# A graph network on one core: attention's shares in PSUM, the sort's comparisons in two halves

**Trace summary.** One profiled execution on the slowest core, in us unless ns is written; L12 is line 12 of the kernel. 1 busy time (PEld: TensorE's weight loads), 2 busy tenths in 40 slices (PEclk: granted clock), 3 DMA queues, 4 the chain that ended last, 5 costly groups with the idle time before them and its releaser, 6 DMA issues. The chain is left out here.

```text
span 19083.9 us, 329500 instructions
## 1 busy us (share of the span) xinstructions
PE 12160.6 (64%) x75855; PEld 10269.6 (54%) x75857; DVE 12690.1 (66%) x29056; ACT 8611.7 (45%) x17507; POOL 11382.2 (60%) x10898
## 2 busy tenths in 40 slices
PE   1344333344444444454448888888878888888887
PEld 0343333344444444444435555555568888888887
DVE  7734444532322222222239999899989999999999
ACT  5522222222233333333217888788845555555554
POOL 4877777777577777777720000000058888888887
PEclk9999999999666666666659999999989999999998
DMA  2123223222211111111443333233322222222223
GB/s 66 13 27 42 39 35 42 33 26 16 17 16 16 16 16 16 16 16 16 15 22 108 105 105 105 91 105 105 105 47 45 45 45 45 45 45 45 45 45 41
DMA packets 2093194, 878.89 MB, mean 46 GB/s; under 512 B 1776184, under 2 KB 1887385, under 8 KB 2089371
## 3 DMA queue, kind: packets, MB, share of 16 engines
q1 hardware_dynamic: 1304906, 568.58, 11.5%
q0 software_dynamic: 321792, 237.88, 10.4%
q10 hardware_dynamic: 466260, 70.16, 2.4%
HBM read 815.65 MB, written 59.70 MB: 46 GB/s over the span
## 5 line engine op out<-in xcount | busy, mean ns | idle before, releaser
L2838 POOL DMA_INDIRECT conv_far<-conv_rows x3232 | 3066.3, 949 | 2859.5 <-DMA tile_ends<-ends_by_src,window_of_tile 2012.1
L2172 POOL DMA_INDIRECT att_far_all<-far_rows_of_nodes,att_ends x3520 | 3648.3, 1036 | 1264.8 <-issue 1066.7
L843 POOL DMA_INDIRECT weighted_far<-in_x_dram,weighted_rows x3232 | 3507.4, 1085 | 996.8 <-issue 985.0
L1096 PE MATMUL weighted_total<-weighted_message,weighted_hot 128*128 128x33 f32 x6464 | 1544.3, 404 | 2767.6 <-ACT weighted_message L1148 2700.6
L1657 PE MATMUL hop_sums_ps<-hop_hots,place_i 128*96 128x512 bf16 x11904 | 2827.7, 380 | 385.8 <-issue 380.6
L1096 PEld LDWEIGHTS weighted_total<-weighted_message,weighted_hot 128*128 128x128 f32 x6464 | 1439.7, 328 | 2832.3 <-issue 2831.9
L2959 PE MATMUL conv_radial_a<-radial,conv_hidden 128*128 128x256 f32 x6464 | 2663.7, 498 | 374.4 <-DVE conv_products_b L3097 300.7
L1583 DVE TENSOR_SCALAR hop_hots<-hop_wide_iota,hop_nodes 128x512 bf16<-128x512 f16 x10416 | 2841.9, 335 | 2.3 <-PE hop_sums_ps L1657 2.3
L2418 DVE TENSOR_TENSOR att_p_local<-att_ends,first_node_by_src 128x8 bf16<-128x8 int32 x440 | 74.7, 170 | 3406.4 <-DMA att_far_all<-far_rows_of_nodes,att_ends 3406.4
L1657 PEld LDWEIGHTS hop_sums_ps<-hop_hots,place_i 128*96 128x96 bf16 x11904 | 1344.0, 123 | 1383.4 <-issue 472.8
L2959 PEld LDWEIGHTS conv_radial_a<-radial,conv_hidden 128*128 128x128 f32 x6464 | 1803.2, 327 | 436.8 <-issue 426.6
(11 more groups left out here) (347 smaller groups left out, 22643.8 us busy)
## 6 DMA issues: line engine op xcount, KB each, us to landing
hop_line<-sources_of_tiles SPq DMA_DIRECT2D x744, 512.0 KB
conv_weights<-weight_by_group SPq DMA_DIRECT2D x808, 128.0 KB
att_far_all<-far_rows_of_nodes,att_ends POOLq DMA_INDIRECT x3520, 2.4
weighted_far<-in_x_dram,weighted_rows POOLq DMA_INDIRECT x3232, 2.4
conv_rows<-edges_by_dst SPq DMA_DIRECT2D x3232, 4.0 KB
conv_far<-conv_rows POOLq DMA_INDIRECT x3232
codes<-codes ACTq DMA_DIRECT2D x14, 2048.0 KB
codes<-codes ACTq DMA_DIRECT2D x56, 512.0 KB, 5.7
```

Source lines behind the costliest of these rows:

```text
L843: pool.indirect_dma_start(far[s][:, j, :], None, table, bass.IndirectOffsetOnAxis(ap=rows[s][:, j, 0:1].bitcast(I32), axis=0)).then_inc(ga ...
L1096: last = pe.matmul(total[:].rearrange("p n c -> p (n c)")[:, bass.ds(at[s % SLOTS * HALVES + j // COLUMNS], width)], hot[b][:, j, :], mess ...
L2172: pool.indirect_dma_start(far[s][:, j, :], None, k.far_dram, bass.IndirectOffsetOnAxis(ap=ends[s][:, j, 1:2], axis=0)).then_inc(gathered[s ...
L2838: pool.indirect_dma_start(far[s][:, j, :], None, k.conv_dram, bass.IndirectOffsetOnAxis(ap=rows[s][:, j, 0:1].bitcast(I32), axis=0)).then_ ...
```

**Old kernel.**

- time, median of 3 runs: 19093.74 us (19085.31 to 19103.71)
- the profiled execution's own time, and its span: 19085.67 us, 19083.9 us
- busy: VectorE, TensorE, GpSimd, ScalarE: 12690.1, 12160.6, 11382.2, 8611.7 us
- gathers of the weighted sum (L843): count, busy, mean, median: 3232, 3507.4 us, 1085 ns, 944 ns
- idle ahead of them, by what ended it: issue 985.0 us, DMA weighted_rows 11.8 us
- gathers of attention (L2172): count, busy, mean, median: 3520, 3648.3 us, 1036 ns, 944 ns
- idle ahead of them, by what ended it: issue 1066.7 us, DMA att_ends 198.2 us
- VectorE's wait for attention's gathers (at L2418): 3406.4 us
- minima and maxima of the sort (L887, L888): 190 each, median 2282 and 2285 ns
- an operation over 1024 values of the sort's buffers (L982): 1226 ns
- attention's message product (L2446): 440, median 1259 ns
- attention's one-hot (L2424): mean 686 ns

**Task.**

```python
# layer 0: weighted sum over the edges, by destination
msg = norm[:, None] * x[src]
agg = segment_sum(msg, dst, n)
...
# layer 1: attention with 4 heads; here src owns the segment, dst is the far end
e = leaky_relu(a_src[:, src] + a_dst[:, dst] + fc_b[0], 0.2)
seg_max = segment_max(e.T, src, n)
e = exp(e - seg_max.T[:, src])
seg_sum = segment_sum(e.T, src, n)
att = e / seg_sum.T[:, src]
msg = att[:, :, None] * hp[:, dst, :]
agg = vmap(lambda m: segment_sum(m, src, n))(msg)
out = agg.mean(axis=0) + bias
```

**Change tried.** Attention: ScalarE writes the shares into free columns of the PSUM bank that holds the pair's terms, and the message product reads them there. TensorE writes that bank again once the message product has read it; the semaphore that told of the terms having been read is gone. Sort: each comparison is issued as two halves, so that a minimum and a maximum over 2048 values become two of each over 1024.

```diff
 def compare(bit, source, target):
     pairs, out = (c[:].rearrange("p (a c b) -> p a c b", c=2, b=1 << bit) for c in (source, target))
     order.wait()
-    order.step(dve.tensor_tensor(out[:, :, 0, :], pairs[:, :, 0, :], pairs[:, :, 1, :], ALU.min))
-    order.step(dve.tensor_tensor(out[:, :, 1, :], pairs[:, :, 0, :], pairs[:, :, 1, :], ALU.max))
+    for half in range(2):
+        if bit < SLOT_BITS - 1:
+            n = WIDTH >> (bit + 2)
+            low, high, least, most = (t[:, half * n:(half + 1) * n, c, :]
+                                      for t in (pairs, out) for c in range(2))
+        else:
+            n = WIDTH // 4
+            low, high, least, most = (t[:, :, c, half * n:(half + 1) * n]
+                                      for t in (pairs, out) for c in range(2))
+        order.step(dve.tensor_tensor(least, low, high, ALU.min))
+        order.step(dve.tensor_tensor(most, low, high, ALU.max))
...
-        p_share = sb("p_share", [P, 2 * PER, HEADS], F32, 2)
+        share = sb("share", [P, PER, HEADS], F32, 2)
...
-        share = [b[:, 0:PER] for b in p_share]
...
+        def share_pair(q):
+            return terms_pair(q)[:, :, 4 * HEADS:5 * HEADS]
...
 def messages(i, q):
     dve.wait_ge(p_share_ready[q % 2], nth(i, q))
     dve.tensor_tensor(
         message_pair(q).rearrange("p j (h w) -> p j h w", h=HEADS),
         spread(far_pair(q)[:, :, :, 0:W].rearrange("p g j w -> p (g j) w"), 2, HEADS),
-        spread(p_share[q % 2][:], 3, W), ALU.mult).then_inc(p_message_ready[q % 2], 1)
+        spread(share_pair(q), 3, W), ALU.mult).then_inc(p_message_ready[q % 2], 1)
...
     wait(n_less)
-    dve.sem_inc(p_terms_read[q % 2], 1)
     cap_scores(q)
...
 def spread_terms(i, q, first):
     if not (first and q < 2):
-        pe.wait_ge(p_terms_read[q % 2], nth(i, q) - 1)
+        pe.wait_ge(p_message_ready[q % 2], nth(i, q) - 1)
...
 def exponents(i, q):
     act.wait_ge(p_score_ready[q % 2], nth(i, q))
-    act.activation(p_share[q % 2][:], p_score[q % 2][:, 1], ACT.Exp).then_inc(p_share_ready[q % 2], 1)
+    act.activation(share_pair(q), p_score[q % 2][:, 1], ACT.Exp).then_inc(p_share_ready[q % 2], 1)
```

More of the change, by code:

```diff
@@ L2142, in terms_pair @@
             return bank.rearrange("p (j n) -> p j n", j=2 * PER)
-        p_hot_ready, p_terms_spread, p_terms_read = (sem(n, 2) for n in (
-            "p_hot_ready", "p_terms_spread", "p_terms_read"))
+        def share_pair(q):
+            return terms_pair(q)[:, :, 4 * HEADS:5 * HEADS]
+        p_hot_ready, p_terms_spread = (sem(n, 2) for n in ("p_hot_ready", "p_terms_spread"))
         p_score_ready, p_share_ready, p_message_ready = (sem(n, 2) for n in (
```

**Effect.** Faster: a run takes 2.7% less time than it did.

The changed kernel takes 18571.18 us (median of 4 runs, 18564.3 to 18574.4) against 19097.73 us before: ratio 0.9725, 95% interval 0.9708 to 0.9741. The profiled execution's span is 18571.4 us. That is some 527 us less.

A forecast was written before the change was run, and what follows sets the result against it. The prediction took GpSimd's gathers to bound both stages: 19,094 less 245 (attention) and 150 (sort) gave 18,699 us, and the chance of an earlier request made 18,685 us likeliest, range 18,550 to 18,800.

The forecast's parts named there:

- GpSimd sets the end of both stages: Weighted sum and attention: GpSimd issues gathers one after another, 0.30 us between them, and VectorE mostly waits for their data.
- A gather is held to the end of the VectorE instruction then running, and let in between two: Weighted sum's comparisons: a gather starting within one ends 0.82 us after the end of the VectorE instruction then running.
- The shares in PSUM, as second operand, free the gathers: Attention: with its shares in PSUM, the message product should stop holding gathers, which it held by 1.03 us.
- strongest way to slower: Share as second operand still holds GpSimd, and four instructions let nobody in between: 38 us slower, 19,135 us; slower's chance 0.02.
- TensorE's new wait costs nothing: Attention: TensorE's new wait is met already, since the node sums ahead of it wait for the same message.
- Attention is worth about 245 us: Attention: the product has three quarters of the 324 us excess, about 245 us; the 0.69 us one-hot stays.
- squared lengths: Attention: the 324 us excess is split between product and one-hot by their squared lengths, 1.26 to 0.69.
- A comparison loses 2.1 to 2.6 us before, some 1.65 after: Sort: halving each of 190 comparisons cuts what gathers lose in it, gaining about 150 us.
- That leaves some 1.65 us: Sort: loss left per halved comparison, a gain of 0.5 to 0.95 us for each of 190.
- The next request comes just past the second end and waits for the third: Halved comparison, instructions of some 1.15 us: a gather enters at the first end; the next asks 1.25 us later.
- VectorE's added time per comparison is hidden: Sort: the 0.2 us that halving adds to VectorE's time per comparison is hidden.

The follow-up runs named there:

- six kernels: Kernel before (19097.73 us); changed kernel (18571.18); changed kernel with shares in SBUF (18892.28), one-hot behind message product (18648.94), comparisons in four (18401.86) or three pieces (18561.94).

**Why the prediction was right.**

Main cause of the 527 us: GpSimd's gathers are the bound of two stages, and VectorE instructions that read both operands from SBUF hold a gather until they end. Attention's message product stopped holding gathers when its shares moved to PSUM (321 us: with the shares alone put back to SBUF the kernel took 18892 us instead of 18571), and the halved comparisons let gathers in more often (204 us: that kernel, whose comparisons are halved, against 19097 us before). The prediction named both mechanisms and gave 18,685 us in a range of 18,550 to 18,800; the measured 18571 lies 21 us above its lower end because both gains were larger: 317 and 204 us of gathers' time, where it had 245 and 150. The mechanism was right and two terms of the sum were about a quarter too small; the width of the range covered them.

- **GpSimd sets the end of both stages.** Right: its busy time fell by 520.6 us and the span by 512.5, while the rest of the span stayed the same to 0.4 us.
- **A gather is held to the end of the VectorE instruction then running, and let in between two.** Right: with halved comparisons gathers end 0.81 us after the first and the third instruction's end. In all six kernels, gathers held by comparisons, products and one-hots end 0.80 to 0.84 us after such an end. The Trainium skill ("SBUF — State Buffer", section "Who interferes with whom") says that a VectorE instruction with two SBUF inputs contends with a GpSimd instruction that reads SBUF, and that one with at most one SBUF input does not, as long as it is outside what the page calls 2-port perf modes. The trace agrees: 1.97 us for a gather in the product before, 0.95 us after.
- **The shares in PSUM, as second operand, free the gathers.** Right. The prediction's strongest way to slower was that a second operand in PSUM would not help; with only the shares put back in SBUF the kernel took 321 us more, so it does help. (The price given there, 38 us on 19,094, comes to 19,132 us, not 19,135.)
- **TensorE's new wait costs nothing.** Right as far as the end goes: with it attention's gathers have a mean of 946 ns, against 944 for one that nothing holds.
- **Attention is worth about 245 us, since the one-hot keeps a quarter of the 324 us excess.** Mis-sized: 317 us of gathers' time went, and 8 us of excess stayed. The step that failed took the excess as shared out by chance, by the squared lengths of product and one-hot. Put down to the instruction that held the gather, in the kernel before it was 310 us on the product (362 gathers) and 17 on the one-hot (63 gathers). The place is not left to chance: VectorE's work on a pair starts when the pair's last gather has landed, and gathers follow each other every 1.25 us, so in most pairs the one-hot falls between two requests. With the one-hot moved behind the product, it held a gather in 364 of the 440 pairs and the kernel took 78 us more; so it does hold, and its price is set by its place.
- **A comparison loses 2.1 to 2.6 us before, some 1.65 after; gain about 150 us.** The first figure was right, the second too high: gathers that start in one of the 190 comparisons lost 423 us before, 2.22 each, and 221 after, 1.16 each. That is 202 of the 204 us by which the stage's gathers became shorter. "That leaves some 1.65 us" failed. It comes to a first wait of half an instruction, some 0.6 us, in every comparison. In places there is one (0.68 and 1.02 us lost at 326 us), but in 151 of the 190 only a single gather is held, by 1.02 us: the others ask before the comparison or just as an instruction starts and go first, as here after the change:

```profile
1464.15 1.22 DVE L896 TENSOR_TENSOR codes<-codes 128x1024 f32<-128x1024 f32 x1
1465.28 1.25 DVE L897 TENSOR_TENSOR codes<-codes 128x1024 f32<-128x1024 f32 x1
1466.45 1.21 DVE L896 TENSOR_TENSOR codes<-codes 128x1024 f32<-128x1024 f32 x1
...
1464.02 0.94 POOL L843 DMA_INDIRECT weighted_far<-in_x_dram,weighted_rows  x1 [0.30 <-issue]
1465.27 0.94 POOL L843 DMA_INDIRECT weighted_far<-in_x_dram,weighted_rows  x1 [0.30 <-issue]
1466.52 1.96 POOL L843 DMA_INDIRECT weighted_far<-in_x_dram,weighted_rows  x1 [0.30 <-issue]
```

- **The next request comes just past the second end and waits for the third.** Right for two pieces: 1.02 us lost at 328.06 and at 1466.52. The third instruction had started 0.07 us ahead of the request in both places. How near that was to getting in is shown by comparisons in four pieces: there the gather starts within some 0.02 us of an instruction's start, gets in, and the kernel takes 18402 us, 169 us less than with two.
- **VectorE's added time per comparison is hidden.** Right, and more so: a comparison takes VectorE 4.64 us after against 4.48 before, and 4.98 in four pieces, with which the stage is 175 us shorter still.

**What to carry to other kernels.**

Where indirect gathers bound a stage, look for gathers longer than their median and for the VectorE instruction that ends 0.8 us before them: one operand in PSUM takes the hold away, and shorter pieces can make it cheaper. The price of a hold is set by how its end falls against the next request, so lay the starts of instructions on one timeline with the gathers' step before dividing; with a step of 1.25 us, pieces of which two took 1.20 to 1.25 us lost almost nothing, pieces of 1.13 us each lost 1.0 us per held gather, and pieces of which two took 1.60 us lost 0.3 us.

**What the runs showed of the hardware.**

- GpSimd holds VectorE hardly at all: where a gather goes first, the VectorE instruction is recorded 0.03 to 0.05 us longer (1.25 against 1.22 us, 0.73 against 0.68; at most 0.07, 2.355 against 2.282 us for a whole minimum before the change), though the gather lasts 0.94 us. What decides is some 0.03 us: in the six kernels none of the 811 gathers that started within 0.03 us of a comparison instruction's recorded start was held, and all of the 611 that started 0.035 to 0.1 us after it were. The Trainium skill ("SBUF — State Buffer", section "SBUF: two separate sides") describes the shared ports as a lock that the one that starts first keeps for the whole instruction; here that held for VectorE's instructions, not for the gathers.
- An operation on one tensor can hold a gather too. In the kernel before, the sort has two sign changes of 0.68 us (L904), shown here as one row; the first ended at 329.92 us, and the gather started at 329.57 ended at 330.73, 0.82 us after. Which mode VectorE ran them in is not shown.

```profile
329.23 1.28 DVE L904 TENSOR_SCALAR codes<-codes 128x1024 f32<-128x1024 f32 x2
...
329.57 1.16 POOL L843 DMA_INDIRECT weighted_far<-in_x_dram,weighted_rows  x1 [0.30 <-issue]
```

- In the weighted sum TensorE's granted clock was 1.00 in the kernel before and 0.50 in the profiled execution after (2.4 and 1.2 GHz). It fell between 250 and 300 us, where TensorE was busy for 3.17 us, as it was before the change. The node sums' matmuls had a median of 402 ns in both. With the shares back in SBUF the clock was 1.00 again, and the weighted sum's gathers took 3299.8 us against 3303.8: the clock took no part in the result.
